# Three edits to an eight-core diffusion-transformer kernel: who sends the row maxima, the order of value products in the top-k attention, and when weights are loaded

## The chip, the cores and the metric

The kernel runs on the eight NeuronCores of one Trainium2 chip. Each core has a matrix engine (TensorE, PE), a vector engine (VectorE, DVE), a scalar engine (ScalarE, ACT), GpSimd (POOL) and SyncE (SP), which here only sends DMA transfers. The eight cores exchange nothing. The metric is the device time in microseconds of the slowest core.

## The reference

The input is x with 2 batches of 1024 tokens of 256 channels, a condition vector per batch and a context of 154 tokens per batch. Four transformer blocks (L0 to L3) run one after the other, all with 16 heads of 16 channels. Cut to what matters:

```
x = x + gate * proj(self_attention(modulated_norm(x)))        # L0, 1024 keys
x = x + proj(cross_attention(norm(x), ctx))                   # L0, masked, 154 keys
x = x + gate * mlp_gelu(modulated_norm(x))                    # L0
x = x + gate * proj(window_attention(modulated_norm(x)))      # L1, windows of 128 tokens
x = x + gate * proj(topk_cross_attention(modulated_norm(x)))  # L1, the 16 best of 154 keys
x = x + gate * mlp_swiglu(modulated_norm(x))                  # L1
x = x + proj(cross_attention(ada_norm(x), ada_norm(ctx)))     # L2
x = x + gate * proj(self_attention(modulated_norm(x)))        # L3, 1024 keys
x = x + proj(cross_attention(norm(x), norm(ctx)))             # L3
x = x + gate * mlp_gelu_tanh(modulated_norm(x))               # L3
```

Every gate, shift and scale is a product of silu(condition) with a modulation matrix.

## The kernel before

Four cores share one batch and each of them computes all 1024 tokens of it until the last layer, where it keeps the 256 tokens that it owns. The work is a row of stages 0 to 7. A stage is a "token stage" (projection, norms, MLP, and the product that makes queries, keys and values) followed by an attention. The attentions are 0 self, 1 cross (masked), 2 window, 3 top-k, 4 cross, 5 self on the owned tokens, 6 cross on the owned tokens. Those on all tokens are called wide in the code; 1, 2 and 4 are the wide short ones, where a query meets few keys.

A wide attention is cut into 8 units (4 groups of 4 heads, times two halves of 512 tokens). Every engine has its instructions written out in a fixed order, and waits on semaphores. Numbers are carried as three bf16 parts to keep fp32 precision; queries go out to DRAM (`q_parts`) in parts and come back broadcast into a stack (`q_stack`, four slots, so unit p + 3 can be loaded once unit p - 1 has been read).

For each unit of a short attention:
- PE makes maximum scores (L1293 in cross, L1297 in window), two units ahead; DVE reduces them to row maxima (L1844, L1847) and splits these in two bf16 parts (L1862, L1865); PE turns them (L1308).
- ACT copies the turned rows to `max_rows` (L1688, function `rows`) and sends them itself with a DMA of 8 KB into two rows of the query stack (L1692). The next unit's exponent scores (L1337 and L1340 in cross, L1332 in window) need that DMA to have landed, because the rows subtract the maximum inside the product.
- ACT takes exponentials (L1705); PE multiplies them with the values (L1404 in cross, L1386 in window); ACT copies the result (L1657), PE turns it (L1537), DVE normalises, PE turns it back (L1545) and ACT writes `o_t` (L1668).

SP's queue, in the attention of stage s (`sp_attention`), goes through the units p: it waits until unit p - 1 has its exponent scores, loads the queries of unit p + 3 (three DMAs, L1021), at one fixed p loads the branch biases and gates of the next stage (`load_branches`: L1149, L1154), and sends a share of the weight loads (L495). `WEIGHTS_DURING[s]` says which stages' weights are loaded there. The gates of a block are first stored to DRAM as rows (`store_gates`, L1136: a DMA of 128 elements of 4 bytes each for every 128 channels), and `load_branches` waits (L1147) until all stores issued so far have landed. SP is an in-order queue: while it waits, nothing behind it is sent.

POOL multiplies the gate into the projection weights of the next stage (L1187, after all weights of that stage have landed) and adds the bias to x (L1194), during the attention.

The top-k attention (`pe_topk`, `act_topk`, `dve_topk`) takes 8 tiles of 128 tokens and two heads per unit. For a tile DVE finds and strikes the best 8 twice (L1919 to L1933), ACT takes two kinds of exponentials (L1749, L1758), POOL subtracts (L1254), PE turns the probabilities (L1602 for the first 128 keys, L1603 for the other 26), and ACT copies them back (L1767, L1775). Every second tile PE makes the value products in `pv`: for each of four heads j a product with the first 128 keys (L1615, called main below) and one with the last 26 keys (L1616, rest), both added into the same 32 partitions 32j to 32j + 31 of the output bank.

Of the kernel before, what the change touches and what calls it, by code (L numbers as in the profile page):

```python
# [26 lines left out]
P = 128  # L27
B, N, D, H, HD = 2, 1024, 256, 16, 16
S, SP = 154, 160
SR = S - P  # L30
# [12 lines left out]
HG = 4  # L43
# [80 lines left out]
def halves(a):  # L124
    return UNITS * (N // CW if a[3] == CW else 1)


def wide(a):
    return a[3] == CW
# [141 lines left out]
def build_program(nc, ins, out):  # L271
# [3 lines left out]
    with ctx:  # L275
# [180 lines left out]

        WEIGHTS_DURING = [[1], [2, 3]] + [[s + 2] for s in range(2, STAGES - 2)] + [[]]

        def weight_list(s):
            st = TOKEN_STAGES[s]
# [153 lines left out]
        def late_split(s):  # L616

            last = order.stages[s][-1]
            return last if last["kind"] == "q" and last["t0"] else None
# [348 lines left out]
        def r_max(a):  # L968

            return R_PAIRS + has_mask(a)  # L970

        def q_view(a, p):
            return q_stack[p % 4][:, 0:HG * a[3]].rearrange("p (j t) -> p j t", j=HG)

# [119 lines left out]
        def sp_attention(sp, s):  # L1094
            a = ATTENTION[s]
            loads = sp_loads(sp, s)

            pieces, HV = sum((weight_pieces(later) for later in WEIGHTS_DURING[s]), []), halves(a)
            if s == 1:
                sp.wait_ge(mod_ready, len(EARLY_ADA) + len(LATE_ADA))  # L1100
            if s == 0:
                store_gates(sp, "L0")

            sp.wait_ge(lin_full, lin_uses(s))
            sp.wait_ge(pair_full, pair_uses(s))
            for p in range(HV):
                if s == 0 and p == 4:
                    sp.wait_ge(mod_ready, len(EARLY_ADA) + 3)
                    load_late_ada(sp, 4)
                    store_gates(sp, "L1")  # L1110
                if 4 <= p + 3 < HV:
                    loads.queries(p + 3)
                if p == (2 if late_split(s) else 0):
                    if s == 1:
                        store_gates(sp, "L3")
                    load_branches(sp, s + 1)

                first, end = (0, HV // 2) if s < 2 else (1, HV)
                if first <= p < end:
                    n = end - first  # L1120
                    load_weights(sp, pieces[len(pieces) * (p - first) // n:len(pieces) * (p + 1 - first) // n])

        def branches(s):

# [443 lines left out]
        def pe_topk(pe, s):  # L1568
            a = ATTENTION[s]
            layer = a[1]  # L1570
            HV = halves(a)
            mb, hb, tb = base(s, "max"), base(s, "half"), base(s, "topk")

            def scores(p, k):
                n = p * 8 + k
                if k == 0:
                    wait_stacks(pe, s, p)
                if n >= 2:

                    pe.wait_ge(max_done, mb + n - 1)  # L1580
                    pe.wait_ge(all_exp_ready, tb * 8 + n - 1)
                t, jp = k // 2, k % 2
                for b in range(2):
                    j = jp * 2 + b
                    last = nc.tensor.matmul(ps[:, PS_MAX + k % 2, b * S:(b + 1) * S], q_view(a, p)[0:R_PAIRS, j, t * P:(t + 1) * P],
                                            k_view(a, unit(a, p))[0:R_PAIRS, j, 0:S], start=True, stop=True)
                last.then_inc(max_full, 1)

            def turn(p, k):
                n = p * 8 + k  # L1590
                t, jp = k // 2, k % 2
                pe.wait_ge(prob_ready, tb * 8 + n + 1)
                if jp == 0:
                    m = p * 4 + t
                    if m >= 2:

                        pe.wait_ge(turned, tb * 4 + m - 1)
                        pe.wait_ge(turned_rest, tb * 4 + m - 1)
                for b in range(2):
                    j = jp * 2 + b  # L1600
                    pr = tk_prob(k % 2)[:, b, :]
                    nc.tensor.transpose(ps[:, PS_EXP + t % 2, j * P:(j + 1) * P], pr[:, 0:P], ident[:, :])  # L1602
                    last = nc.tensor.transpose(ps[0:SR, PS_EXP + 2 + t % 2, j * P:(j + 1) * P], pr[:, P:S], ident[:, :])  # L1603
                last.then_inc(turn_full, 1)

            def pv(p, t):
                u = unit(a, p)
                m = p * 4 + t
                pe.wait_ge(turned, tb * 4 + m + 1)
                pe.wait_ge(turned_rest, tb * 4 + m + 1)  # L1610
                if t == 0 and p:
                    pe.wait_ge(raw_ready, hb + p)
                for j in range(HG):
                    dst = ps[32 * j:32 * j + 32, PS_OUT, t * P:(t + 1) * P]
                    nc.tensor.matmul(dst, v_ctx[:, layer, u * HG + j, :], turned_main(t % 2)[:, j, :], start=True, stop=False)  # L1615
                    last = nc.tensor.matmul(dst, v_topk_rest[0:SR, u * HG + j, :], turned_last(t % 2)[:, j, :], start=False, stop=True)  # L1616
                last.then_inc(pv_done, 1)

            scores(0, 0)
            scores(0, 1)  # L1620
            token_banks_free(pe, s)
            for p in range(HV):
                for k in range(8):
                    if k + 2 < 8:
                        scores(p, k + 2)
                    elif p + 1 < HV:
                        scores(p + 1, k + 2 - 8)
                    if k:
                        turn(p, k - 1)
                    elif p:  # L1630
                        turn(p - 1, 7)
                    if k == 5 and p:
                        turn_raw(pe, s, p - 1, 0)
                    if k % 2 == 0 and k >= 4:
                        pv(p, k // 2 - 2)
                    elif k % 2 == 0 and p:
                        pv(p - 1, k // 2 + 2)
                    if k == 0 and p >= 2:
                        turn_norm(pe, s, p - 2)
            turn(HV - 1, 7)  # L1640
            turn_norm(pe, s, HV - 2)
            pv(HV - 1, 2)
            pv(HV - 1, 3)
            return last_outputs(pe, s)
# [28 lines left out]
        def act_attention(act, s):  # L1673
# [10 lines left out]
            def rows(p):  # L1684
                n = 2 * HG * W // P
                act.wait_ge(rows_full, rb + p + 1)
                act.wait_ge(rows_loaded, 16 * (rb + p))
                nc.scalar.activation(max_rows[0:n, :], ps[:, turned_bank(a), :].bitcast(BF16)[0:n, 0:P], ACT.Copy).then_inc(rows_ready, 1)  # L1688

                act.wait_ge(rows_ready, rb + p + 1)  # L1690
                r = r_max(a)
                nc.scalar.dma_start(q_view(a, p)[r:r + 2, :, :].rearrange("p j t -> p (j t)"), max_rows[0:n, :]).then_inc(rows_loaded, 16)  # L1692

            def exp_step(p, e):
                n = p * E + e
# [593 lines left out]
```

## Time and profile before

| | us |
|---|---|
| runs, median of 3 (lowest to highest) | 1112.39 (1111.95 to 1113.15) |
| the profiled execution, its own time | 1109.18 |
| its span on the slowest core, core 4 | 1107.4 |
| spans of all cores | 1074.1 to 1107.4 |
| PE busy on core 4 | 963.6 (87%) |
| DVE busy on core 4 | 654.1 (59%) |
| ACT busy on core 4 | 527.2 (48%) |
| L1615 and L1616 together, PE busy on core 4 | 58.7 + 58.0 |

The profile is one execution of the program. Busy time says how long an engine had an instruction of its own in work, not that this work set the end: that has to be read stage by stage, from the chain of work that ended last and from the waits. On core 4 the attentions run about from 309 to 385 us (1, cross), 480 to 540 (2, window), 560 to 735 (3, top-k) and 862 to 928 (4, cross); the token stage with the swiglu MLP from 735 to 862.

### The profile page before, as it was taken

To read this page: it belongs to the slowest core of one execution; us is meant where nothing else is said; L and a number is where in the kernel's file an instruction comes from. 1 tells how busy PE (TensorE), PEld (TensorE's weight loads), DVE (VectorE), ACT (ScalarE), POOL (GpSimd) and SP (SyncE) were. 2 spreads that over 40 slices of the span, in tenths; PEclk is the share of its full clock that TensorE was granted. 3 is DMA by queue.
4 is the path that set the end of the run, shared out by engine and by line. 5 is a ranking of instruction groups with operands and counts; after the bars stand their busy time and mean duration, and the time that the engine had idled before them with its cause. 6 is when DMAs were issued, how large, how long until landed. Compare 5 with 4: busy or idle time off the path is not lost.

```text
span 1107.4 us, 16568 instructions; the slowest of 8 cores (1074.1 to 1107.4 us)
## 1 busy us (share of the span) xinstructions
PE 963.6 (87%) x5536; PEld 471.6 (43%) x5536; DVE 654.1 (59%) x1916; ACT 527.2 (48%) x926; POOL 260.3 (24%) x324
## 2 busy tenths in 40 slices
PE   4888999999977799977879999999999798899577
PEld 2532233332422366655534444454646234434235
DVE  6987788884464331465488979942113665674321
ACT  2525566667534531435467857831111365347232
POOL 5412805300110330212143325612000111210020
PEclk9879899999978899968868959978888689889757
DMA  7563302000066000296032010000000420550110
GB/s 243 166 152 112 34 23 83 8 1 1 14 178 130 20 1 0 70 229 193 10 110 62 26 44 2 2 1 0 1 0 15 134 69 4 169 141 2 43 34 10
DMA packets 46663, 70.17 MB, mean 63 GB/s; under 512 B 13930, under 2 KB 35058, under 8 KB 45810
## 3 DMA queue, kind: packets, MB, share of 16 engines
q1 hardware_dynamic: 45346, 68.81, 23.0%
q8 instruction: 45, 0.74, 0.3%
q14 instruction: 40, 0.33, 0.1%
q10 hardware_dynamic: 1232, 0.30, 0.1%
HBM read 52.46 MB, written 14.62 MB: 61 GB/s over the span
## 4 chain that ended last, share of the span: by engine, by line
PE 60%; DVE 16%; issue 8%; DMA 6%; ACT 5%; SPq 3%; POOL 1%; ACTq 0%; DVEq 0%; POOLq 0%
PE ps L737 9%; PE ps L719 9%; PE ps L1288 7%; PE ps L1365 6%; PE ps L1323 5%; DMA work<-work 4%; PE ps L749 3%; PE ps L1404 3%; DVE work L1844 2%; DVE work L1841 2%; PE ps L1615 2%; PE ps L1616 2%; SPq L1055 2%; ACT work L1705 2%; PE ps L1537 2%
## 5 line engine op out<-in xcount | busy, mean ns | idle before, releaser
L1705 ACT ACTIVATE work<-ps 128x1024 f32<-128x1024 f32 (+1 forms) x232 | 222.0, 982 | 165.7 <-PE ps L1365 54.1
L1841 DVE TENSOR_REDUCE work<-ps 128x1 f32<-128x512 f32 x320 | 212.4, 689 | 44.4 <-PE ps L1288 42.5
L1288 PE MATMUL ps<-work 96*128 96x512 bf16 x320 | 132.6, 419 | 9.3 <-DVE work L1841 7.9
L643 POOL TENSOR_TENSOR work<-work,minus_half 128x2 f32<-128x2 f32 (+1 forms) x36 | 27.2, 756 | 439.7 <-DVE work L855 439.7
L737 PE MATMUL ps<-work,weights 128*128 128x512 f32 (+1 forms) x224 | 104.4, 633 | 2.7 <-ACT work L778 2.7
L1844 DVE TENSOR_REDUCE work<-ps 128x2 f32<-128x308 f32 x144 | 62.5, 475 | 60.6 <-PE ps L1293 58.2
L1323 PE MATMUL ps<-work 98*128 98x512 bf16 x256 | 78.4, 388 | 4.9 <-DMA work<-work 3.4
L881 DVE TENSOR_TENSOR x<-x,ps 128x512 f32<-128x512 f32 (+1 forms) x34 | 21.7, 638 | 102.9 <-PE ps L719 102.6
L1365 PE MATMUL ps<-work,v_ones 128*32 128x256 f32 (+1 forms) x960 | 80.5, 409 | 0.6 <-ACT work L1705 0.6
L1288 PEld LDWEIGHTS ps<-work 96*128 96x128 bf16 x320 | 31.2, 98 | 103.9 <-DVE work L1841 77.5
L1254 POOL TENSOR_TENSOR work<-work 128x308 f32<-128x308 f32 x64 | 53.6, 837 | 92.7 <-ACT work L1758 77.0
L1814 DVE RECIPROCAL work<-ps 128x16 f32<-128x16 f32 (+1 forms) x48 | 11.7, 243 | 107.8 <-PE ps L1537 107.5
L749 PE MATMUL ps<-work,weights 128*128 128x512 f32 (+1 forms) x144 | 66.0, 610 | 9.5 <-ACT work L778 7.1
L719 PE MATMUL ps<-weights,work 128*128 128x256 f32 x288 | 71.0, 413 | 2.4 <-ACTq L812 1.4
L737 PEld LDWEIGHTS ps<-work,weights 128*128 128x128 f32 x224 | 47.6, 214 | 56.6 <-issue 54.6
L719 PEld LDWEIGHTS ps<-weights,work 128*128 128x128 f32 x288 | 59.5, 208 | 14.4 <-ACTq L812 2.9
L1668 ACT ACTIVATE o_t<-ps,small 64x256 f32<-64x256 f32 (+1 forms) x96 | 43.3, 451 | 43.9 <-PE ps L1545 41.6
L634 POOL TENSOR_TENSOR work<-work 128x512 bf16<-128x512 f32 (+1 forms) x36 | 46.6, 1294 | 74.8 <-DVE work L843 74.8
L1293 PE MATMUL ps<-work 96*128 96x154 bf16 (+1 forms) x288 | 45.5, 273 | 20.0 <-DVE work L1844 5.7
L1615 PE MATMUL ps<-work,v_ctx 128*32 128x128 f32 x256 | 58.7, 316 | 1.7 <-ACT work L1775 1.7
L778 ACT ACTIVATE work<-ps,mod 128x512 f32<-128x512 f32 (+1 forms) x30 | 21.3, 762 | 78.7 <-PE ps L683 78.7
L1616 PE MATMUL ps<-work,v_ctx_rest 26*32 26x128 f32 x256 | 58.0, 311 | 0.0
(136 smaller groups left out, 1594.6 us busy)
## 6 DMA issues: line engine op xcount, KB each, us to landing
q_parts<-work SPq DMA_DIRECT2D x20, 384.0 KB, 2.8
work<-q_parts SPq DMA_DIRECT2D x37, 192.0 KB, 3.5
work<-q_parts SPq DMA_DIRECT2D x37, 128.0 KB, 3.3
k_parts<-work SPq DMA_DIRECT2D x12, 384.0 KB, 2.6
work<-k_parts SPq DMA_DIRECT2D x24, 192.0 KB, 3.5
work<-k_parts SPq DMA_DIRECT2D x24, 128.0 KB, 3.3
work<-q_parts SPq DMA_DIRECT2D x37, 64.0 KB, 3.1
weights<-in_L_xcond_w_ada SPq DMA_DIRECT2D x1, 2304.0 KB, 8.8
```

What stands on the lines that cost most here:

```text
L719: last = nc.tensor.matmul(ps[:, n % 4, at * D:(at + 1) * D], src, w[:, k, :], start=(k == 0), stop=(k == ks - 1))
L737: last = nc.tensor.matmul(ps[:, n % 4, 0:W], w[:, k, mm * P:(mm + 1) * P], xt[it["xt"] % 2][:, k, 0:W], start=(k == 0), stop=(k == KT - 1))
L749: last = nc.tensor.matmul(ps[:, n % 4, 0:wq], w[:, k, col:col + P], xt[it["xt"] % 2][:, k, 0:wq], start=(k == 0), stop=(k == KT - 1))
L1254: nc.gpsimd.tensor_tensor(tk_prob(k % 2), tk_exp(k % 2), tk_rest[k % 2], ALU.subtract).then_inc(prob_ready, 1)
L1288: last = nc.tensor.matmul(dst, qs[0:R_PAIRS, j, t * P:(t + 1) * P], k_cols(a, u, R_PAIRS, j, kh * CW, CW), start=True, stop=True)
L1323: last = nc.tensor.matmul(dst, k_cols(a, u, R_ALL, j, kt * P, P), qs[0:R_ALL, j, :], start=True, stop=True)
L1365: last = nc.tensor.matmul(out_bank[32 * j:32 * j + 32, cols], v_ones[:, kt, u * HG + j, :], pr[:, j % 2 * CW + cols.start:j % 2 * CW + col ...
L1615: nc.tensor.matmul(dst, v_ctx[:, layer, u * HG + j, :], turned_main(t % 2)[:, j, :], start=True, stop=False)
L1616: last = nc.tensor.matmul(dst, v_topk_rest[0:SR, u * HG + j, :], turned_last(t % 2)[:, j, :], start=False, stop=True)
L1705: nc.scalar.activation(dst, src, ACT.Exp, scale=SCALE).then_inc(exp_done, 1)
L1841: ins_ = nc.vector.tensor_reduce(rows_max[:, j, t, kh:kh + 1], src, AX.X, ALU.max)
L1844: ins_ = nc.vector.tensor_reduce(negs[:, jp * 2:jp * 2 + 2, t], src[:, 0:2 * S].rearrange("p (a s) -> p a s", a=2), AX.X, ALU.max, negate= ...
```

## The change

Three edits. First, the DMA of the row maxima of units 2 to 7 in attentions 1, 2 and 4 is sent by SP and not by ACT (`rows_by_sync`); units 0 and 1, and all other attentions, keep the old way. SP sends the rows of unit p + 1 in step p, after the queries of unit p + 3. Second, `pv` of the top-k attention makes the four mains first and then the four rests. Third, the loads are in another order: in attention 1 the weights of stage 2 come in units 0 to 3 and those of stage 3 in units 5 to 7 (before, both in units 0 to 3); the weights of stage 4 come in top-k's units 1 to 3 (before, in the window attention, which now loads none); those of stage 5 in top-k's units 4 to 7. The gates of L3 are stored at the start of attention 1 (before, in its unit 2), and the branches of stage 2 are loaded in its unit 4 (before, in unit 2).

```diff
-        WEIGHTS_DURING = [[1], [2, 3]] + [[s + 2] for s in range(2, STAGES - 2)] + [[]]
+
+        WEIGHTS_DURING = [{1: (0, 4)}, {2: (0, 4), 3: (5, 8)}, {}, {4: (1, 4), 5: (4, 8)}, {6: (1, 8)}, {7: (1, 4)}, {}]
...
+        def rows_by_sync(a, p):
+
+            return a[0] in ("cross", "window") and wide(a) and p >= 2
+
+        def rows_to_stack(a, p):
+
+            r = r_max(a)
+            return q_view(a, p)[r:r + 2, :, :].rearrange("p j t -> p (j t)"), max_rows[0:2 * HG * a[3] // P, :]
+
...
-            pieces, HV = sum((weight_pieces(later) for later in WEIGHTS_DURING[s]), []), halves(a)
+            HV = halves(a)
+            branches_after = {1: 4}.get(s, 2 if late_split(s) else 0)
             if s == 1:
                 sp.wait_ge(mod_ready, len(EARLY_ADA) + len(LATE_ADA))
+                store_gates(sp, "L3")
...
-                if p == (2 if late_split(s) else 0):
-                    if s == 1:
-                        store_gates(sp, "L3")
+                if p + 1 < HV and rows_by_sync(a, p + 1):
+                    sp.wait_ge(rows_ready, base(s, "maxrow") + p + 2)
+                    sp.dma_start(*rows_to_stack(a, p + 1)).then_inc(rows_loaded, 16)
+                if p == branches_after:
                     load_branches(sp, s + 1)
-
-                first, end = (0, HV // 2) if s < 2 else (1, HV)
-                if first <= p < end:
-                    n = end - first
-                    load_weights(sp, pieces[len(pieces) * (p - first) // n:len(pieces) * (p + 1 - first) // n])
+                for later, (first, end) in WEIGHTS_DURING[s].items():
+                    if first <= p < end:
+                        n, pieces = end - first, weight_pieces(later)
+                        load_weights(sp, pieces[len(pieces) * (p - first) // n:len(pieces) * (p + 1 - first) // n])
...
+                cols = slice(t * P, (t + 1) * P)
                 for j in range(HG):
-                    dst = ps[32 * j:32 * j + 32, PS_OUT, t * P:(t + 1) * P]
-                    nc.tensor.matmul(dst, v_ctx[:, layer, u * HG + j, :], turned_main(t % 2)[:, j, :], start=True, stop=False)
-                    last = nc.tensor.matmul(dst, v_topk_rest[0:SR, u * HG + j, :], turned_last(t % 2)[:, j, :], start=False, stop=True)
+                    nc.tensor.matmul(ps[32 * j:32 * j + 32, PS_OUT, cols], v_ctx[:, layer, u * HG + j, :], turned_main(t % 2)[:, j, :],
+                                     start=True, stop=False)
+                for j in range(HG):
+                    last = nc.tensor.matmul(ps[32 * j:32 * j + 32, PS_OUT, cols], v_topk_rest[0:SR, u * HG + j, :],
+                                            turned_last(t % 2)[:, j, :], start=False, stop=True)
                 last.then_inc(pv_done, 1)
...
+                if rows_by_sync(a, p):
+                    return
                 act.wait_ge(rows_ready, rb + p + 1)
-                r = r_max(a)
-                nc.scalar.dma_start(q_view(a, p)[r:r + 2, :, :].rearrange("p j t -> p (j t)"), max_rows[0:n, :]).then_inc(rows_loaded, 16)
+                nc.scalar.dma_start(*rows_to_stack(a, p)).then_inc(rows_loaded, 16)
```

On SP, in attention 1 of the kernel before, from the weights of unit 1 on (`work7` is the query stack, the three loads from `q_parts` are the queries of one unit, `weights0` the buffer of stage 2):

```order
L495 DMA weights0<-in_L0_xcond_fc1_w 128x1024
L495 DMA weights0<-in_L0_xcond_fc2_w 128x768 x2
L1021 DMA work7<-q_parts 48x1x2048
L1021 DMA work7<-q_parts 32x1x2048
L1021 DMA work7<-q_parts 16x2048
L1136 DMA gate_rows<-mod 128x1 x4
L1149 DMA branch_bias<-in_branch_bias 128x256 x2
L1154 DMA branch_gate<-gate_rows 128x256
L495 DMA weights0<-in_L0_xcond_fc2_w 128x512
L495 DMA weights0<-in_L1_xcond_w_qkv 128x768
```

On SP in the change, from the last query store of the token stage to the weights of unit 1 (`work6` holds `max_rows`; the weights and queries are the same as above):

```order
L561 DMA q_parts<-work9 128x3x512 x2
L1148 DMA gate_rows<-mod 128x1 x4
L496 DMA weights0<-in_L0_xcond_ca_proj_w 128x512
L496 DMA weights0<-in_L0_xcond_fc1_w 128x1024
L1031 DMA work7<-q_parts 48x1x2048
L1031 DMA work7<-q_parts 32x1x2048
L1031 DMA work7<-q_parts 16x2048
L1127 DMA work7<-work6 2x16x128
L496 DMA weights0<-in_L0_xcond_fc1_w 128x1024
L496 DMA weights0<-in_L0_xcond_fc2_w 128x768
```

The gate stores have moved from between the queries and the branch loads of unit 2 to the very start, and a DMA of maximum rows now stands behind every set of queries.

On ACT in attention 1 before, around the rows of unit 3 (`work0` to `work3` are exponentials):

```order
L1688 ACTIVATE work6<-ps 32x128
L1692 DMA work7<-work6 2x16x128
L1705 ACTIVATE work0<-ps 128x1024
L1657 ACTIVATE work4<-ps 128x512
L1705 ACTIVATE work0<-ps 128x512
```

On ACT in the change at the same place:

```order
L1703 ACTIVATE work6<-ps 32x128
L1721 ACTIVATE work0<-ps 128x1024
L1672 ACTIVATE work4<-ps 128x512
L1721 ACTIVATE work0<-ps 128x512
L1721 ACTIVATE work3<-ps 128x1024
```

The copy of the rows stays on ACT and the DMA behind it is gone; that holds for 18 units in all.

On PE in the top-k attention before, the end of a turn and the first half of a `pv` (`v_ctx` and `v_ctx_rest` hold the values of the first 128 and the last 26 keys):

```order
L1603 MATMUL ps<-ident,work 26x128
L1615 MATMUL ps<-work,v_ctx 32x128
L1616 MATMUL ps<-work,v_ctx_rest 32x128
L1615 MATMUL ps<-work,v_ctx 32x128
L1616 MATMUL ps<-work,v_ctx_rest 32x128
```

On PE in the change, the end of a turn, a whole `pv`, and the next scores and turn:

```order
L1615 MATMUL ps<-ident,work 26x128
L1627 MATMUL ps<-work,v_ctx 32x128 x4
L1630 MATMUL ps<-work,v_ctx_rest 32x128 x4
L1597 MATMUL ps<-work 128x154 x2
L1614 MATMUL ps<-ident,work 128x128
```

Main and rest of one head no longer alternate; four mains stand together, and four rests.

## Rows read from the trace of the kernel before

**Rows 1.** Cores: span and mean granted TensorE clock.
```profile
core 4: 1107.4 us, clock 0.866
core 5: 1106.3 us, clock 0.876
```

**Rows 2.** Windows, swiglu token stage, core 1, then 5: busy PE, PEld, DVE, ACT, POOL; clock.
```profile
740.00:862.00 122.00, 114.76 (x397) 66.58 (x394) 38.72 (x92) 27.05 (x41) 13.91 (x19) 0.96 0.05 14
740.00:862.00 122.00, 117.89 (x321) 66.77 (x319) 32.87 (x78) 21.80 (x32) 13.24 (x18) 0.82 0.04 12
```

**Rows 3.** Chain that ended last, attention 1, core 4: start, us, what.
```profile
334.14 8.48 DMA work<-work
...
354.62 9.53 DMA work<-work
...
373.98 0.62 ACTq L1692
```

**Rows 4.** Timeline of SP, attention 1, core 4: start, us, instruction.
```profile
328.01 1.38 SPq L495 DMA_DIRECT2D weights<-in_L_xcond_fc_w  x3
...
333.11 1.85 SPq L1136 DMA_DIRECT2D gate_rows<-mod  x4
343.48 0.81 SPq L1149 DMA_DIRECT2D branch_bias<-in_branch_bias  x2
```

**Rows 5.** Windows, attention 1, core 4: as rows 2, then DMA share, GB/s.
```profile
329.00:333.00 4.00, 3.63 (x30) 1.41 (x28) 3.14 (x10) 2.08 (x4) 0.00 (x0) 1.00 0.98 288
...
337.40:343.40 6.00, 2.11 (x14) 0.78 (x14) 2.57 (x8) 0.88 (x2) 0.00 (x0) 0.85 0.00 0
344.00:364.00 20.00, 13.26 (x91) 5.01 (x83) 9.47 (x24) 8.39 (x14) 6.50 (x10) 0.84 0.79 140
```

**Rows 6.** Windows, attention 1, core 5: the same columns.
```profile
338.00:344.00 6.00, 5.39 (x38) 2.33 (x34) 3.74 (x11) 2.22 (x3) 0.00 (x0) 0.74 0.84 47
```

**Rows 7.** Timeline of SP, window attention, core 4.
```profile
486.56 8.65 SPq L1055 DMA_DIRECT2D work<-k_parts  x12
...
496.24 1.80 SPq L1021 DMA_DIRECT2D work<-q_parts  x3
```

**Rows 8.** Chain that ended last, window attention, core 4.
```profile
497.47 3.73 DMA work<-q_parts
...
506.64 6.12 DMA work<-work
...
521.35 0.62 ACTq L1692
```

**Rows 9.** Windows inside the top-k attention, core 4: as rows 2.
```profile
642.00:666.00 24.00, 24.00 (x100) 11.33 (x98) 17.68 (x101) 14.72 (x41) 5.85 (x7) 0.50 0.00 1
670.00:715.00 45.00, 41.62 (x285) 21.00 (x284) 44.22 (x257) 38.55 (x107) 28.09 (x37) 1.00 0.01 2
```

**Rows 10.** Timeline of PE, end of top-k, core 4.
```profile
720.35 0.41 PE L1615 MATMUL ps<-work,v_ctx 128*32 128x128 f32 x2
720.69 0.40 PE L1616 MATMUL ps<-work,v_ctx_rest 26*32 26x128 f32 x2
...
723.02 0.33 PE L1602 MATMUL ps<-ident,work 128*128 128x128 f32 x1
...
726.25 0.38 PE L1615 MATMUL ps<-work,v_ctx 128*32 128x128 f32 x2 [1.75 <-ACT work L1775]
...
734.51 2.08 PE L719 MATMUL ps<-weights,o_t 128*128 128x256 f32 x4
```

**Rows 11.** Chain that ended last, attention 1, core 4: value products of cross.
```profile
326.24 1.71 PE ps L1404 x8
...
378.27 1.00 PE ps L1404 x8
```

**Rows 12.** Waits of DVE in top-k, core 4, then 5: us, times, longest us.
```profile
DVE work L1919 <- PE ps L1585: 14.8, 8, 3.1
DVE work L1919 <- PE ps L1585: 4.6, 2, 3.1
```

## The prediction

> **What bounds the kernel now.** I read the cores first. The time is that of the slowest core, and two are almost level: core 4 with 1107.4 us and core 5 with 1106.3 [rows 1]. In the swiglu token stage core 1 starts 397 matrix passes in 122 us at clock 0.96, core 5 only 321 at 0.82, with PE busy nearly all the time on both [rows 2]. Core 5 would have needed 122 x (1 - 321/397) = 23 us less at core 1's clock. That is why cores 4 and 5 are last. The change touches nothing in that stage, so I keep it as it is and return to it as a rival.
>
> Next I read the chain that ended last, through the stages that the change touches.
>
> In attention 1 the chain runs through DMAs of the maximum rows: 8 KB that take 8.48, then 9.53 us [rows 3]. SP's timeline says why the first is late: the four gate stores are issued at 333.11, and the next load, of the branches, follows at 343.48 [rows 4]. Between them the transfer windows go from a share of 0.98 (288 GB/s) to 0.00 [rows 5]. The DMA engines move nothing, yet the row DMA sent at 334.14 lands at 342.62, about when SP's wait for the stores ends. Behind the stall, 344 to 364, loads run at 140 GB/s with a share of 0.79 [rows 5]. So this attention is bound by transfers, by one stall and then a backlog. Core 5's stall looks different (0.84 at 47 GB/s, [rows 6]), and I don't know whose stores those are; both readings price the stall alike.
>
> In the window attention the chain also holds query loads (3.73 us) and a row DMA (6.12) [rows 8]. SP there issues 12 loads of keys for 8.65 us, and the queries at 496.24 [rows 7].
>
> In the top-k attention DVE has the most work: 44.22 of 45 us at full clock. In a stretch at half clock PE is busy 24.00 of 24 us and DVE 17.68 [rows 9]. DVE's waits for score products are 14.8 us on core 4 and 4.6 on core 5 [rows 12]. So PE limits only where its clock is low, and core 4 has more of that than core 5.
>
> **The change, part by part.**
>
> *Value products.* In the present order a main and a rest follow each other in the same 32 partitions. Each product is two passes, so a row "x2" is one product; eight of them, from 720.35 to 723.02, take 2.67 us, or 0.33 each, one behind the other [rows 10]. The nearest row for the new order is the cross attention's: four mains of 512 columns in four different column groups (x8 passes) take 1.00 us at full clock and 1.71 at low [rows 11], against some 4 x 0.33 x 4 if they were in line. Scaled to 128 columns that is 0.25 and 0.43 us for four. The rests have 26 rows; no row shows such products side by side, so their bounds are that (0.25) and in line (1.33). I take the first, nearer in kind, with some start-up: 0.6 us for a pv instead of 2.67 at full clock, and about 1.0 instead of (734.51 - 726.25)/2 = 4.1 at low clock [rows 10].
>
> At full clock DVE hides all of it (0.78 us of 45 are idle there), so the gain is nothing; that cover would be gone only if PE's share of 41.62 grew. In the low stretches PE gets 3.1 us per pair of tiles back. There PE had 24.00 against DVE's 17.68 [rows 9], so a cut of a quarter brings the two level, and DVE becomes the bound. Of core 4's 14.8 us of waits 3.1 is start-up [rows 12], the longest wait of both cores; the other 11.7 go down to about 1: a gain of 10.5. On core 5: 4.6 - 3.1, some 1. At the end, two pv stand alone ahead of the projection, 8.26 us [rows 10]. The second still has to await the last turned copies, so I keep about 2.1 us: a gain of 6 on both cores (bounds 5 to 7).
>
> *Rows sent by SP.* ACT spends 0.62 us on each such issue when it stands on the chain, as once in attention 1 and once in the window [rows 3, 8]. With attention 4 taken like attention 1, that is 1.2 us for attentions 1 and 4; the window's is counted below. The price is order: SP's row DMA stands behind the three query loads of unit p + 3 and behind the weights of the step before, and if max_rows is late, all loads of that step wait on SP. The DMA itself had no free path before either: it took 8.48 us with the engines at 0.00 and 9.53 behind loads [rows 3, 5].
>
> The Trainium skill, page "DMA: Bandwidth & Descriptors", section "Queues, rings and completion order", says that the write to a semaphore lands only after every earlier write of that DMA engine, across its queues. The rows agree: 8 KB needed 8.48 us beside a share of 0.00. By that rule the rows would still wait for the gate stores, whichever engine sends them.
>
> *Gate stores at the start of attention 1.* The stores are not removed. About 8.5 us from the first to the landing stay, now in front of the first loads, and the branches' wait for them in unit 4 finds them done. Counting from SP's place at the start (about 326, as unit 0's weights run until after 328.01), the stores land about 334. What needs a transfer meanwhile are the rows of units 0 to 2; the queries of units 0 to 2 are already in the stack. Unit 2 then begins about 2 us late, a loss. What comes back: after the stall the loads need not also make room for branches and the rest of two stages' weights. From the shapes, until the last queries there are now 3.07 MB of weights and 1.54 MB of queries, before 3.58 + 0.38 (branches) + 1.54. The 0.9 MB less is 3.1 us at 288 GB/s and 6.4 at 140 [rows 5]. With the 1 to 2 us that the stall itself overlaps better with the start, less the 2 us of unit 2, I take a gain of 4 us for attention 1; bounds a loss of 3 (nothing saved, unit 2 three late) and a gain of 10 (all of the 8.5 hidden, and the bytes). The branches of stage 2 come two units later. POOL's gating takes 6.5 us in the 20 us of 344 to 364 [rows 5]; started at 352 it is done ahead of 374, where the last unit's rows are only issued [rows 3]. Cost nothing.
>
> *Weights out of the window attention.* 3.6 MB leave it. The row DMA of 6.12 us goes to about 2.5 (a query load there, with weights beside it, takes 3.73, [rows 8]): a gain of 3.6, and 0.62 at two unit boundaries, 1.2. But the rows of unit 2 now stand behind 12 key loads and four sets of queries on SP, issued until 498.04 [rows 7]; they land with the queries at 497.47 + 3.73 = 501.2 [rows 8], about 2.3 us late. Net 2.5; bounds a loss of 2 and a gain of 8 (every row and query wait of [rows 8] but 2 us). The weights go to top-k, where the DMA share is 0.01 [rows 9]: hidden, as units 1 to 3 leave four more units before stage 4 needs them.
>
> **The sum.** Core 5: 4 + 2.5 + 1.2 + 1 + 6 = 14.7, so 1106.3 - 14.7 = 1091.6. Core 4: 4 + 2.5 + 1.2 + 10.5 + 6 = 24.2, so 1083.2. Core 5 is then the last. The profiled execution's own time was 1109.18, 1.8 above its span of 1107.4: 1091.6 + 1.8 = 1093.4. The median of the runs is 1112.39, 3.2 more than the profiled execution; I carry half of that: **1095 us**. Adding each part's bounds on core 5 with one part off at a time gives 1087 to 1102.
>
> **Rivals.**
>
> *The clock of the swiglu stage changes* (chance 0.18). Top-k gets shorter by 16 us on core 4, by 7 on core 5, and so cores meet the MLP at other moments. If the 0.82 of [rows 2] goes away on both, 23 us come back, and other cores decide: about 1075. For it: it strikes two of eight cores, and the same code runs at 0.96 on core 1. Against it: nothing in the stage is changed, and it may strike other cores instead.
>
> *Slower: rows behind the backlog in attention 1* (0.05). Per step SP sends 0.77 MB of weights and 0.38 of queries; at 140 GB/s that is 8.2 us, and with 3.5 us for the rows behind it 11.7 per unit. By [rows 3] and the last issue, four units from 334.14 to 373.98 took 9.96 each. If in units 2 to 5 the rows wait out the whole backlog, that is 4 x 1.7 = 7, and the stall ahead of unit 2 another 6 or so: 13 us lost in place of 4 gained, and with 1.2 and the window's 2.5 lost too, 1115. It decides where a step's loads land later than the next unit's maximum is copied. For it: the low rate of 140 GB/s. Against it: the same bytes were ahead of the rows before, with 0.9 MB more.
>
> By the same section of the Trainium skill each DMA engine goes round between the queues that have work. By that, rows on ACT's own queue pass SP's loads, and on SP's they don't: this rival. The 9.53 us on ACT's queue [rows 3] do not look like passing.
>
> *The products don't run side by side* (0.08): the 26-row rests stop the groups. Then the 8.26 at the end shrinks by 2 at most and the body not at all, 1103.
>
> *Attentions 1 and 2 gain nearly their upper bounds* (0.06): 6 + 5 more, 1084.
>
> **Chances.** The forecast has 0.63; its own range is 1087 to 1102. Below 1087 lie the clock and the large gain (0.24, some of it above 1075), above 1107 the slower rival and a little more. The range 1075 to 1107 leaves out about 0.15. A measurement tells 0.2%, 2.2 us, from no change: faster 0.92 (all but the slower rival and what lies near it), same 0.03, slower 0.05.
>
> **What would show it.** In attention 1: the 0.00 stretch now at the start, ahead of the first queries, and no gap on SP before the branches; row DMAs on SP below 8 us. In the window attention: row DMAs near 2.5 us, no weights on SP. In top-k: four mains with nearly one start, two pv at the end near 2 us, DVE's waits for scores near 3 us on every core. In the swiglu stage: clock 0.82 on cores 4 and 5 again. Wrong would make it above all another clock there, or row DMAs of attention 1 that wait for every load ahead of them.

## The result, and the profile after

The change takes 1080.35 us against 1112.76, the median of four runs each; the ratio is 0.9719 (95% interval 0.967 to 0.9769), 2.8% faster. The profiled execution took 1078.45 us, with a span of 1076.6 us on core 7. The forecast was 1095 us, range 1075 to 1107: the time lies in the range, and the gain is 32 us where 17 were forecast.

The cores first, as in [rows 1]: span and mean granted clock.

```profile
core 4: 1073.6 us, clock 0.851
core 5: 1062.1 us, clock 0.856
...
core 7: 1076.6 us, clock 0.847
```

Another core is last now. To see which stage gave what, I cut each core's trace where a projection begins (the first L719, now L720, after an attention), so that a stage is a token stage with the attention behind it. In us:

| stage | before, mean (lowest to highest core) | change | core 4, before and now |
|---|---|---|---|
| up to the end of attention 0 | 295.0 (288.8 to 302.9) | 294.2 (287.3 to 301.4) | 289.5, 295.8 |
| with attention 1 | 96.5 (93.3 to 98.8) | 98.6 (95.9 to 102.4) | 95.7, 99.6 |
| with the window attention | 154.4 (152.6 to 155.9) | 150.1 (147.6 to 152.3) | 154.6, 152.3 |
| with top-k | 194.3 (182.8 to 202.5) | 175.9 (174.6 to 177.2) | 194.7, 175.6 |
| swiglu with attention 4 | 177.7 (171.8 to 194.6) | 174.0 (171.8 to 176.3) | 193.7, 176.0 |
| the rest | 176.3 | 174.2 | 179.1, 174.3 |

On core 4 that makes -6.3 - 3.9 + 2.3 + 19.1 + 17.7 + 4.8 = 33.7 us. Two stages carry it: top-k, and swiglu. The first and the last row hold no edit; what they give or take on one core lies within what the cores differ by.

**Top-k.** The timeline of PE on core 4 at full clock and at the end of the stage, at low clock (the fields of [rows 10]; L1627 are mains, L1630 rests, L1557 the next work of PE):

```profile
701.32 0.43 PE L1627 MATMUL ps<-work,v_ctx 128*32 128x128 f32 x8
701.68 0.42 PE L1630 MATMUL ps<-work,v_ctx_rest 26*32 26x128 f32 x8
702.03 0.44 PE L1557 MATMUL ps<-ident,work 128*128 128x128 f32 x2
...
720.93 0.66 PE L1627 MATMUL ps<-work,v_ctx 128*32 128x128 f32 x8 [1.75 <-ACT work L1791]
721.52 0.65 PE L1630 MATMUL ps<-work,v_ctx_rest 26*32 26x128 f32 x8
722.10 0.66 PE L1627 MATMUL ps<-work,v_ctx 128*32 128x128 f32 x8
722.68 0.65 PE L1630 MATMUL ps<-work,v_ctx_rest 26*32 26x128 f32 x8
723.26 1.22 PE L720 MATMUL ps<-weights,o_t 128*128 128x256 f32 x2
```

Four products (eight passes) take hardly longer than one did (0.43 us, before 0.41): a pv at full clock is 702.03 - 701.32 = 0.71 us where it was 2.67, and the two at the end 723.26 - 720.93 = 2.33 where they were 8.26 [rows 10]. The windows of the same stretches as [rows 9]:

```profile
642.00:666.00 24.00, 18.15 (x153) 10.29 (x154) 23.79 (x139) 19.98 (x56) 8.37 (x10) 0.69 0.10 36
670.00:715.00 45.00, 35.02 (x280) 19.35 (x277) 44.21 (x257) 37.67 (x105) 28.94 (x39) 0.61 0.01 2
```

DVE is busy nearly all the time in both (23.79 of 24 and 44.21 of 45 us), though PE's granted clock is lower than before in the second (0.61 for 1.00). DVE's waits for scores, as in [rows 12], read the same on all eight cores of the change; the second view is core 1 of before:

```profile
DVE work L1935 <- PE ps L1597: 3.1, 1, 3.1
```

```profile
DVE work L1919 <- PE ps L1585: 21.2, 11, 3.1
```

Only the start-up wait is left. So the stage has one length on all cores, and those that had waited most gained most: core 1 goes from 202.4 to 176.0.

**Swiglu.** The columns are those of [rows 2], followed by the DMA share and GB/s; the stretch is 122 us from about 7 us behind the stage's first projection, cores 1 and 4:

```profile
716.00:838.00 122.00, 112.12 (x393) 62.82 (x393) 48.13 (x113) 28.52 (x41) 16.42 (x20) 0.94 0.10 31
...
730.00:852.00 122.00, 112.54 (x375) 63.35 (x374) 46.23 (x108) 27.13 (x39) 15.80 (x20) 0.90 0.10 30
```

Core 4's clock is 0.90 where it was 0.82, its stage 17.7 us shorter. Nothing in this stretch was edited. Before, cores 4 and 5 alone of their die were slow here, at 193.7 and 194.6 us; now all four cores of that die lie a little behind, at 175.6 to 176.3. (The stretch of core 1 in [rows 2] began 11 us ahead of its stage and took in the end of top-k; from the place used here it has 393 passes at 0.93, so the reading of [rows 2] stands.)

**Attention 1.** SP's timeline on core 7, then core 6, then the chain and the windows of core 7:

```profile
327.06 1.90 SPq L561 DMA_DIRECT2D q_parts<-work  x2
339.46 1.76 SPq L1148 DMA_DIRECT2D gate_rows<-mod  x4
...
342.20 7.40 SPq L1031 DMA_DIRECT2D work<-q_parts  x3
349.65 0.72 SPq L1127 DMA_DIRECT2D work<-work  x1
```

```profile
324.03 1.90 SPq L561 DMA_DIRECT2D q_parts<-work  x2
328.15 1.76 SPq L1148 DMA_DIRECT2D gate_rows<-mod  x4
```

```profile
328.58 10.74 DMA q_parts<-work
...
343.42 6.19 SPq L1031
349.65 6.35 DMA work<-work
```

```profile
331.00:339.00 8.00, 7.54 (x45) 2.60 (x43) 3.94 (x12) 3.39 (x5) 0.00 (x0) 0.65 0.03 0
...
342.00:350.00 8.00, 0.00 (x0) 0.00 (x0) 0.00 (x0) 0.00 (x0) 0.00 (x0) 0.59 0.48 20
350.00:360.00 10.00, 3.96 (x18) 1.40 (x19) 0.01 (x1) 1.51 (x3) 0.00 (x0) 0.50 0.99 230
```

On core 7 there are two stalls, not one. The second is that of [rows 4, 5], now ahead of the first loads: 20 GB/s, the issue of one query load takes 6.19 us, the rows of unit 2 are sent only at 349.65, and no compute engine does anything from 342 to 350. The first comes before this core has issued a gate store: its query store takes 10.74 us, with a share of 0.03.

Which cores have the first stall says whose stores make it. Core 6 sends its gate stores 4.1 us after its query stores, core 7 12.4 us after. Each core's SP, on that core's own clock (us):

| cores | one core: query stores, gate stores sent | the other |
|---|---|---|
| 1 and 0 | 321.54, 325.65 | 330.91, 340.20 |
| 2 and 3 | 326.64, 330.76 | 333.36, 344.19 |
| 5 and 4 | 318.97, 323.07 | 327.47, 338.18 |
| 6 and 7 | 324.03, 328.15 | 327.06, 339.46 |

In each of the pairs 0/1, 2/3, 4/5 and 6/7 the core that comes first is free (4.1 us) and the one that comes second is held (9 to 12 us). Core 6, the first of its pair, is held later: a query load that it sends behind its own stores takes 18.13 us. So a core pays for two sets of stores, its own and that of the other. The trickle of [rows 6] fits: core 5 of before had not yet sent its own gate stores (347.05), and core 4 had (333.11).

**Window attention.** The chain on core 4 (SP's first key load, its last, the first row DMA on SP):

```profile
493.22 0.55 SPq L1065
...
507.86 0.58 SPq L1065
...
511.35 2.22 DMA work<-work
```

SP's issuing of keys and queries is on the chain for 18 us, then one row DMA of 2.22 us for the 6.12 of [rows 8]; no later DMA is on it.

### The profile page after: what moved, and what is told of

It is laid out like the page before. It is cut to its first block, busy times and chain, and to the rows that moved or that the text cites. A ratio compares the mean times of both kernels' runs of the same rounds, so it can differ in the third digit from the quotient of the medians.

```text
span 1076.6 us, 16568 instructions; the slowest of 8 cores (1058.0 to 1076.6 us)
## 1 busy us (share of the span) xinstructions
PE 906.3 (84%) x5536; PEld 450.6 (42%) x5536; DVE 651.1 (60%) x1916; ACT 528.2 (49%) x926; POOL 258.0 (24%) x324
## 4 chain that ended last, share of the span: by engine, by line
PE 58%; DVE 18%; issue 9%; DMA 5%; ACT 5%; SPq 3%; POOL 1%; ACTq 0%; DVEq 0%; POOLq 0%
PE ps L738 9%; PE ps L720 9%; PE ps L1300 8%; PE ps L1377 6%; PE ps L750 6%; PE ps L1335 5%; DVE work L1860 3%; PE ps L1416 3%; DMA work<-work 2%; DVE work L1857 2%; DVE work L1935 2%; DVE work L1941 2%; ACT work L1721 2%; PE ps L759 2%; PE ps L1305 2%
## 5 line engine op out<-in xcount | busy, mean ns | idle before, releaser
L738 PE MATMUL ps<-work,weights 128*128 128x512 f32 (+1 forms) x224 | 95.1, 587 | 2.7 <-ACT work L779 2.7
L882 DVE TENSOR_TENSOR x<-x,ps 128x512 f32<-128x512 f32 (+1 forms) x34 | 21.7, 639 | 98.6 <-PE ps L720 98.2
L750 PE MATMUL ps<-work,weights 128*128 128x512 f32 (+1 forms) x144 | 67.9, 625 | 9.7 <-ACT work L779 7.3
L1300 PEld LDWEIGHTS ps<-work 96*128 96x128 bf16 x320 | 31.0, 98 | 104.2 <-DVE work L1857 77.9
L720 PE MATMUL ps<-weights,work 128*128 128x256 f32 x288 | 65.6, 390 | 2.5 <-ACTq L813 1.4
L738 PEld LDWEIGHTS ps<-work,weights 128*128 128x128 f32 x224 | 44.6, 200 | 50.8 <-issue 48.7
L720 PEld LDWEIGHTS ps<-weights,work 128*128 128x128 f32 x288 | 55.7, 195 | 12.8 <-ACTq L813 2.8
L779 ACT ACTIVATE work<-ps,mod 128x512 f32<-128x512 f32 (+1 forms) x30 | 21.4, 765 | 76.2 <-PE ps L684 76.2
L1765 ACT ACTIVATE work<-ps,work 128x154 f32<-128x154 f32 x128 | 42.8, 386 | 20.7 <-DVE work L1941 20.4
L1597 PE MATMUL ps<-work 96*128 96x154 bf16 x128 | 25.7, 301 | 32.0 <-ACT work L1765 31.8
## 6 DMA issues: line engine op xcount, KB each, us to landing
weights<-in_L_xcond_w_ada SPq DMA_DIRECT2D x1, 2304.0 KB, 10.6
```

The source lines that it names most:

```text
L720: last = nc.tensor.matmul(ps[:, n % 4, at * D:(at + 1) * D], src, w[:, k, :], start=(k == 0), stop=(k == ks - 1))
L738: last = nc.tensor.matmul(ps[:, n % 4, 0:W], w[:, k, mm * P:(mm + 1) * P], xt[it["xt"] % 2][:, k, 0:W], start=(k == 0), stop=(k == KT - 1))
L750: last = nc.tensor.matmul(ps[:, n % 4, 0:wq], w[:, k, col:col + P], xt[it["xt"] % 2][:, k, 0:wq], start=(k == 0), stop=(k == KT - 1))
L1300: last = nc.tensor.matmul(dst, qs[0:R_PAIRS, j, t * P:(t + 1) * P], k_cols(a, u, R_PAIRS, j, kh * CW, CW), start=True, stop=True)
```

## The experiments

Means over the cores of the profiled execution, in us (in brackets lowest to highest core), and the ratio to before on the same chip:

| kernel | attention 1 | window | top-k | ratio (95% interval) |
|---|---|---|---|---|
| e1, products alone | 95.1 (89.2 to 99.4) | 154.9 | 175.8 (175.3 to 176.5) | 0.9793 (0.9719 to 0.9867) |
| e2, rows alone | 99.9 (95.7 to 102.0) | 149.7 | 200.5 (190.4 to 211.1) | 1.0019 (0.9984 to 1.0054) |
| e3, loads alone | 102.3 (98.9 to 107.0) | 152.2 | 198.2 (189.3 to 202.6) | 1.0014 (0.9974 to 1.0055) |
| e4, gates in top-k | 83.8 (82.6 to 86.0) | 149.8 | 177.4 (176.2 to 178.7) | 0.9614 (0.9548 to 0.9679) |
| e5, change again | 100.7 (94.2 to 103.9) | 149.2 | 176.1 (174.7 to 176.9) | 0.9766 (0.9714 to 0.9818) |
| e6, old products | 100.3 (97.2 to 103.1) | 149.7 | 204.3 (197.2 to 211.8) | 1.0032 (0.9996 to 1.0067) |
| e7, gates in unit 2 | 95.3 (90.8 to 101.4) | 149.3 | 176.1 | 0.9695 (0.9637 to 0.9752) |
| e8, rows by ACT | 86.3 (83.2 to 89.7) | 152.1 | 177.3 (175.2 to 181.1) | 0.9666 (0.9595 to 0.9738) |
| e9, gates twice | 115.0 (113.5 to 117.2) | 149.3 | 176.3 | 0.9862 (0.9838 to 0.9887) |
| e10, pairs | 99.5 (92.0 to 104.2) | 149.6 | 178.8 (177.2 to 180.2) | 0.9779 (0.9762 to 0.9796) |
| e11, window weights | 83.0 (82.5 to 83.5) | 149.8 | 176.2 | 0.9599 (0.9578 to 0.9621) |
| e12, gates late | 83.2 (82.6 to 84.2) | 149.1 | 175.8 | 0.9625 (0.9552 to 0.9697) |

Kernels e1 to e4 ran on one chip, e5 to e8 on another, e9 to e12 on a third. On all three the swiglu stage with attention 4 took 171.4 to 173.7 us on every core, with old products and new. Before has no trace on these chips; the stages of attention 1 and the window in e1, which leaves them as they were, stand in for it on the first (95.1 and 154.9, and 96.5 and 154.4 in the trace of before).

**e1** is before with the product loop of the change.

> The kernel before with the regrouped value products alone. Theory A, the products alone free PE in the top-k attention: its stage takes about 176 us on every core, as in the change (175.9 on average, before 194.3), and the stages of attentions 1 and 2 stay at about 96.5 and 154.4. On the end: core 5 of before would go from 1106.3 to about 1099 if two cores still run the swiglu stage at clock 0.82, and the run then takes about 1102. Theory B, the shorter top-k also ends the long low-clock stretch there: every core then ends near 1075 to 1080 and the run takes about 1081.

Measured: 1083.29 us. The stage of top-k is the change's, 175.8, and the other two stay as they were. Theory B's time came, but not by its cause: no traced kernel of this chip had the low clock in the swiglu stage, e2 and e3 with their long top-k neither. DVE's waits on core 4, which had 14.8 in the trace of before [rows 12]:

```profile
DVE work L1922 <- PE ps L1585: 3.1, 1, 3.1
```

**e2** is before with the DMA of the rows moved to SP:

```diff
+                if p + 1 < HV and rows_by_sync(a, p + 1):
+                    sp.wait_ge(rows_ready, base(s, "maxrow") + p + 2)
+                    sp.dma_start(*rows_to_stack(a, p + 1)).then_inc(rows_loaded, 16)
...
+                if rows_by_sync(a, p):
+                    return
```

> The kernel before with the rows of units 2 to 7 sent by SP, nothing else. Theory A, who sends them is nearly without effect: attentions 1, 2 and 4 within 2 us of before, the run within 0.3% of 1112. Rival, rows behind the backlog on SP: the stage of attention 1 is 5 us or more longer than its 96.5, and the run about 1118. Second rival, a real gain from the freed ACT and from order: the stages of attentions 1 and 2 are 3 us shorter each, about 1105.

Measured: no difference in the run, as theory A had it, but as a sum of two: the window stage is 4.7 us shorter, attention 1 3.4 longer. The chain there (core 4) holds the gate stores, since SP waits for them with the next unit's rows behind it:

```profile
340.39 10.24 DMA gate_rows<-mod
...
354.86 5.32 DMA work<-work
...
362.18 9.07 DMA work<-work
```

**e3** is the change with the old products and with all rows sent by ACT.

> The kernel before with the new load order alone (gate stores at the start of attention 1 among it). Theory A: attention 1 loses about 2 us by the gate stores at its start, the window attention gains about 4 by the weights that left it, top-k and swiglu as before: about 1110. Rival: the new order is what ends the low clock of the swiglu stage, by other arrival times: about 1092, with top-k still at 194 on average.

Measured: theory A in the time, but attention 1 loses 5.8 where 2 was expected, and the window gains 2.2 where 4 was. The rival's time did not come. Whether the order of loads can end the low clock is not tested by this: e2, without it, has no low clock on this chip either.

**e4** moves the L3 stores:

```diff
             if s == 1:
                 sp.wait_ge(mod_ready, len(EARLY_ADA) + len(LATE_ADA))
-                store_gates(sp, "L3")
...
+                if s == 3 and p == 1:
+                    store_gates(sp, "L3")
```

> The change with one thing more: the gates of L3 are stored in top-k's unit 1 and not at the start of attention 1. Theory A, the 4-byte stores stop all transfers of a core and slow those of the other cores, and cost attention 1 of the change its 8 to 10 us stall twice: the stage of attention 1 falls from 98.6 to about 90, top-k stays at 176, the run about 1072. Rival, something other than the stores sets attention 1 (its bytes): the stage stays at 96 or more and the run at 1080.

Measured: attention 1's stage is 83.8, 15 to 17 us under the change (98.6, and 100.7 in e5), more than expected, and the run 1063.7 us. Top-k's stage, which has the stores now, is 1.5 us longer than the change's.

**e5** is the change itself.

> The change itself, on the chip of the next three kernels, so that they can be set against it. Theory A, nearly all of its gain is the products, and the two other edits cancel: the ratio lies within 0.5% of the 0.979 that the products gave alone. Rival, the other edits bring 5 to 8 us of their own once top-k runs at DVE's pace: 0.972 as first measured.

Measured: 0.9766, between the two; the intervals of e1, e5 and the first measurement overlap. That the other edits bring anything of their own is not shown.

**e6** is the change with the old product loop.

> The change with the value products in their old order: rows by SP and the new load order together. Theory A: top-k is back at 194 to 200 us with a spread of 20 between cores, attention 1's stage at 99 to 102, the window's at 150, and the run within 0.5% of before. Rival, the two edits together do what neither did alone: ratio 0.99 or lower.

Measured: theory A. Without the new products nothing of the gain is left. DVE's waits, cores 6 and 5:

```profile
DVE work L1932 <- PE ps L1597: 29.9, 15, 3.1
...
DVE work L1932 <- PE ps L1597: 18.0, 10, 3.1
```

**e7** is the change with the stores behind the queries of attention 1's unit 2.

> The change with the gate stores of L3 back in unit 2 of attention 1 (branches stay in unit 4). Theory A, the stores cost the same wherever they stand in attention 1, as they stop the transfers of their own core and slow the others': stage of attention 1 between 95 and 100, run within 0.5% of the change. Rival, what costs is that they stand ahead of the first rows and queries: the stage falls to 90 or less, run about 1070.

Measured: 95.3, at the edge of theory A; against e5 the stage is 5.4 us shorter and the ratio 0.7% lower, with intervals that overlap. So of the 17 us that the stores cost at the start, some 12 are left in unit 2 (against e4's 83.8, from another chip).

**e8** is e4 with all rows sent by ACT.

> Gates of L3 in top-k's unit 1, new load order, regrouped products, but all rows sent by ACT again. Theory A, who sends the rows matters little once no store stalls: attention 1's stage within 1 us of 83.8, the window's within 2 us of 149.8, the run within 0.3% of the kernel with the gates in top-k. Rival, rows on SP save the issue of 0.62 us and a detour: both stages 3 us longer, run about 1070.

Measured: nearer to the rival. Against e4, on another chip, attention 1's stage is 2.5 us longer, the window's 2.3; the windows of e5 to e7 on this chip, with rows by SP, took 149.2 to 149.7 for the 152.1 here. The two runs' intervals overlap.

**e9** issues the stores twice:

```diff
                 store_gates(sp, "L3")
+                store_gates(sp, "L3", gate_again)
```

> The change with the gate stores of L3 issued twice at the start of attention 1, the second time into a scratch tensor that nobody reads (it adds 512 four-byte writes per core and leaves nothing out). Theory A, the time goes into the small writes themselves, one by one: without them the stage of attention 1 took 83.8, with them once 98.6 to 100.7, so twice gives 112 to 118, and the run about 1092 to 1096. Rival, one fixed wait for a landing: 100 to 103, run within 0.3% of the change.

Measured: theory A, 115.0. With none, one and two sets of stores at the start the stage takes 83 (e11, e12), 99.5 (e10, with the change's attention 1) and 115.0 on this chip. Both stalls have grown, on core 0 in the chain:

```profile
329.09 17.24 DMA q_parts<-work
...
352.35 13.58 SPq L1032
365.97 5.75 DMA work<-work
```

The 17.24 us of the query store end at 346.33, and this core's first gate store is issued at 346.47: it is not its own stores that hold it up. Core 1, the other of its pair, had sent its first at 328.77.

**e10** takes the heads two by two:

```diff
+                for pair in range(0, HG, 2):
+                    for j in (pair, pair + 1):
...
+                    for j in (pair, pair + 1):
```

> The change with the products of top-k in pairs: mains of heads 0 and 1, their rests, then heads 2 and 3. Theory A, products run side by side only where neighbours in the queue write other partitions: a value product takes about 1.4 to 1.6 us at full clock (2.67 in line, 0.86 with four together) and 2.2 to 2.6 at low. PE then still stays below DVE's pace in the body, so the top-k stage is at 176 to 179 and only the two products at the end cost 2 to 3 us: run within 0.4% of the change, on the slower side. Rival, any break of the alternation is enough or four are needed: 0.9 us or 2.7 us a value product, and in the second case a stage of 190 or more.

Measured: theory A. The timeline of PE on core 3 (L1628 mains, L1631 rests):

```profile
640.75 0.41 PE L1628 MATMUL ps<-work,v_ctx 128*32 128x128 f32 x4
641.09 0.41 PE L1631 MATMUL ps<-work,v_ctx_rest 26*32 26x128 f32 x4
641.43 0.41 PE L1628 MATMUL ps<-work,v_ctx 128*32 128x128 f32 x4
641.77 0.41 PE L1631 MATMUL ps<-work,v_ctx_rest 26*32 26x128 f32 x4
```

Four steps of 0.34 us make 1.36, half of 2.67: a step of two products takes the time of one. DVE's waits stay at 3.1 to 3.2 us, so the body needs no more than this. The two pv at the end, at low clock, take 4.56 us on core 0, from 725.45 to 730.01, for 2.33 in the change, and the stage is 2 to 3 us longer. The 0.86 us for four together in the expectation was a pv in which the clock rose; at full clock it is 0.71.

**e11** is e12 with the weights of stage 4 back in the window attention.

> Gates of L3 in top-k's unit 6, rows by SP, regrouped products, and the weights of stage 4 back in the window attention's units 1 to 7 (those of stage 5 in top-k's units 1 to 7). Theory A, once SP sends the rows the weights beside them cost nothing: window stage 149 to 150.5, as with rows by SP alone (149.7), run equal to the next kernel within 0.3%. Rival, both edits are needed: window stage 152 to 154, run 3 us longer.

Measured: theory A. With the rows on SP the window stage is 149.8 with the weights and 149.1 without.

**e12** is e4 with the stores in unit 6.

> The change with the gates of L3 stored in top-k's unit 6, behind the last query load. Theory A, in unit 1 the stall still held up query stores and loads (stage of top-k 177.4 against 175.9); in unit 6 nothing waits for a load: top-k 175.5 to 176, attention 1 at 83.8, run about 1062, equal to or up to 2 us below the kernel with the gates in unit 1. Rival, the stall in unit 6 meets the start of stage 4 (its weights are late): the top-k stage above 178.

Measured: 83.2 and 175.8, as expected; 1063.89 us. The windows on core 7, where the change had 0 and 20 GB/s:

```profile
331.00:339.00 8.00, 7.50 (x60) 2.85 (x61) 5.74 (x16) 4.91 (x8) 0.00 (x0) 1.00 0.97 265
...
342.00:350.00 8.00, 7.42 (x59) 2.71 (x57) 5.29 (x16) 5.50 (x9) 0.00 (x0) 1.00 0.67 188
```

Kernels e4, e11 and e12 beat before, and the change too: their ratios are 0.9599 to 0.9625 against its 0.9719 and, in e5, 0.9766, with intervals clear of e5's. E11 is the lowest, at 1060.41 us and 0.9599, and the intervals of the three overlap.

## Why the prediction was right in its range and short in its number

**Products: right.** They run side by side, 26-row rests too: 0.71 and 1.17 us a pv where 0.6 and 1.0 were taken, 2.33 at the end where 2.1 was. On core 4 the stage gained 19.1 (forecast 16.5), on core 5 7.1 (forecast 7). E6 shows that without them there is no gain.

**Who is last: wrong.** The step that failed is "Core 5 is then the last". It priced top-k at 7 us, by a core whose DVE had waited 4.6 us for scores; core 4 had 14.8, the others 10.6 to 21.4. The time follows the cores as a whole, whose top-k lost 18.4 us on average. E5 and e6 show it best: one chip, the swiglu stage at 171.5 to 172.7 us on every core of both, a difference in the products alone, and 30 us between the two runs, with 28.2 between the mean top-k stages. So a gain of this size needs no change of clock.

On the first chip the clock changed besides: the prediction kept the 0.82 of [rows 2] in its sum, and on core 4 this gave way to 0.90, worth 17.7 us there. That is the event and about the time of the first rival, with a chance of 0.18. Its cause as told there, the shorter top-k, is not borne out: e6 keeps the long one, on another chip, without the low clock. Why cores 4 and 5 had it in the first profile stays open. Without it core 1, at 1101.1, would have been the last of that profile, so the low clock had set about 6 us of the end. That the time fell into the range is in part luck. Core 5, forecast to end at 1091.6, ended at 1062.1: attention 1, the window and top-k gave it 10.1 us of the 44.2 (the sum had 14.7 for all edits), the swiglu stage with its clock 18.3, and the time up to attention 0, where nothing was edited, 11.8. The range of the parts, 1087 to 1102, missed; by the bounds as stated, with one part off at a time, its lower end is 1089.

**Attention 1: wrong in sign.** Forecast a gain of 4, measured a loss of 2.1 (3.9 on core 4), the mean inside the bound of a loss of 3. The step that failed: "About 8.5 us from the first to the landing stay", priced as the stall of one core. A second stall comes ahead of it or behind it, and the traces put it on the stores of the other core of the pair. In the five traces with the stores at the start (change, e3, e5, e9, e10) 16 cores send their gate stores 9 to 19 us after their query stores and the rest 4.1 to 5.2, and each of the 16 is the second of its pair; the first of a pair is never held there. The four second ones that are free send their query stores 2.4 and 4.5 us ahead of the other's gate stores or over 20 us behind them. A late place among all cores is not enough: in e10 cores 6 and 7 send their query stores at 329.31 and 329.86 and are free, while cores 2 and 5 send theirs at 326.31 and 326.51, behind cores 3 and 4 of their pairs, and are held. The stall grows with the stores (10.74 us on core 7 of the change, 17.24 on core 0 of e9), and without them there is 265 GB/s in its place. These are the cores' own clocks; by how much the cores start apart no trace shows. At the start both stalls hold up what has no cover yet, the queries and rows that the first units need.

The Trainium skill, "DMA: Bandwidth & Descriptors", section "Specifications", gives at least 512 B as the smallest transfer for line rate, with a read-modify-write below it. The stores here are of 4 B, and 2 KB of them per core cost 15 to 17 us; that it is the read-modify-write, no run here shows.

**Rows and weights: the sign right, the source wrong.** The window stage gained 4.3 us where 2.5 was forecast. The step that failed put 3.6 of it on the weights that leave; by e2 the rows alone give 4.7, by e3 the weights alone 2.2, and by e11 the weights nothing once SP sends the rows. The loss of 2.3 for rows behind key loads did not show as a longer stage, though the issuing is on the chain. The rival of rows that wait behind a backlog of loads is not borne out: without the stores, attention 1 takes 83.0 to 83.8 us with SP's rows (e4, e11, e12) and 86.3 with ACT's (e8, on another chip). With the stores in unit 2 the order on SP does cost, 3.4 us in e2, as rows stand behind SP's wait for the stores. In attention 4 the 0.62 us that was forecast is not seen: 171.8 to 172.9 on the six cores at full pace before, 171.7 to 172.6 on cores 0 to 3 now.

## What to carry to other kernels

Products that write different column groups ran side by side here only as neighbours in the queue, so a main and a rest into the same group should not alternate; two at a time halved their time, four cut it from 2.67 to 0.71 us. Once PE falls below the pace of the next engine, all cores get that engine's length, and the slowest gains most, so price such an edit on every core and not on the one that is last for another reason. Put stores of a few bytes each where no core waits for a transfer, neither the one that issues them nor the other of its pair.

## What the runs showed of the hardware

512 stores of 4 B per core cost 15 to 17 us of an attention, a second set 15 more, with transfers at 0 to 20 GB/s meanwhile. The other core of the pair (0/1, 2/3, 4/5, 6/7) stalls too before it has issued one, with a share of 0.03 on core 7, while cores of other pairs go on. While transfers stood still, the issue of one DMA on SP took 6.19 us, and 13.58 with two sets.

The low clock of [rows 2] held two cores of a die alone: cores 4 and 5 took 193.7 and 194.6 us, cores 6 and 7 of that die 172.4 and 172.9, as the other die's cores did. The Trainium skill, "TensorE: Matmul & The Clock Gate", Part 1, tells of a limiter that takes a whole die to 13/16, some 0.81. This profile agrees with the level (0.82) and not with the whole die.
